# Sixteen sequences through two attention stages: the looped steady slots written out with constant waits

## The chip, the core and the metric

The kernel runs on one core of a Trainium2 chip. A core has five engines with an instruction stream each: TensorE (matrix products; its weight loads are shown apart), VectorE, ScalarE, GpSimd and SyncE, which here only starts transfers. They meet through semaphores: an instruction raises one when it ends, another waits until it has reached a value. The metric is the device time of one execution in microseconds, a median over runs.

## The reference

For each of 16 sequences (512 positions, width 128, 16 heads of 8):

```
xn = layernorm(x)
q, k, v = heads(xn Wq + bq), heads(xn Wk + bk), heads(xn Wv + bv)
o = merge(softmax(q k' / sqrt 8) v) Wo + bo                       # "own" attention, 512 keys
rq = heads(o Wrq + brq); rk, rv from the past: 2 blocks of 256 keys, the same for all sequences
r = mean over the 2 blocks of merge(softmax(rq rk' / sqrt 8) rv)  # "past" attention
gate = sigmoid([o, r] Wg + bg);  s = o (1 - gate) + r gate
g = silu(((silu(xn Wgate') * (xn Wup')) Wdown'))                  # weights are dequantized integers
out = x + s * g
```

## The kernel before

Each sequence goes through two **stages**, "own" and "past", of 64 tiles each (16 heads by 4 blocks of 128 queries). A tile takes two passes. The first computes the scores with queries on the partitions (a maxima tile, line 682, into one of three PSUM banks MX), and VectorE reduces each to its row maximum (line 840). GpSimd splits the maxima into two parts (lines 1008, 1010), TensorE transposes them into Z, and SyncE writes them as an extra lane of the stacked queries. The second pass computes the scores transposed with the maximum subtracted (a score tile, line 697, into one of three banks SC), ScalarE takes the exponential (line 757), and TensorE weighs the values with it (line 714, four tiles at a time, into bank CT).

Time is cut into **slots** of 16 **beats**. In a slot, TensorE runs the second pass of one stage and, four beats ahead, the first pass of the next stage, tile for tile in turn. One beat is four maxima tiles, four score tiles and one weighing of values, and behind it at most one small task: a projection, a transpose, a step of the feed-forward part, all of which share one PSUM bank, Z, so that each waits until the one before has been emptied (`free_Z`, line 569). Which small task stands in which beat is written out by hand in tables: `first_slots` (7 slots), `odd_slot` and `even_slot` for the steady part, `last_slots` (8). An odd slot holds the exponentials of sequence i's own stage and the maxima of sequence i-1's past stage; an even slot holds the exponentials of that past stage and the maxima of the own stage of i+1. All five engines walk the same tables. "Own" of sequence i and "past" of i-1 thus lie side by side, and sequence i+1 is being prepared in the beats' small tasks.

The steady slots, sequences 3 to 12, are a loop on each engine, five turns of four slots (odd, even, odd, even), since the buffers alternate by the parity of the sequence:

```
def loop_slots():
    i = Count(2, LOOP_FIRST)
    return [odd_slot(i), even_slot(i), odd_slot(i + 1), even_slot(i + 1)]
```

`Count(a, c)` is the number c in the first turn and a more in each further one. `Count.at(turn)` gives a plain number outside the loop, and inside it an expression in the loop's register, so that a wait in the loop is for the value of a register, worked out by an instruction ahead of it. `hold` puts an empty instruction ahead of some operations of the loop on VectorE and GpSimd. The first slot of `last_slots` is again an `odd_slot`, for sequence 13, with three feed-forward steps added at beats 8, 10 and 11 and the row statistics at beat 8, and with constants in all its waits.

Of the kernel before, what the change touches and what calls it, by code (L numbers as in the profile page):

```python
# [66 lines left out]
class Count:  # L67


    def __init__(self, a, c):  # L70
        self.a, self.c = a, c

    def __add__(self, n):
        return Count(self.a, self.c + n)

    def __sub__(self, n):
        return Count(self.a, self.c - n)

    def __mul__(self, n):
        return Count(self.a * n, self.c * n)  # L80

    __rmul__ = __mul__

    def __gt__(self, n):
        assert not (self.c <= n and self.a > 0), "zero in the first turn"
        return self.c > n

    def at(self, turn):
        return self.c if turn is None else turn * self.a + self.c


def stage(kind, i):

    n = i.c if i.a == 0 else None
    if kind == "own":
        return Count(0, n) if n in (0, 1, 2) else Count(0, 2 * n - 2) if n == BATCH - 1 else 2 * i - 1
    if n == 0 or n == BATCH - 3:
        return Count(0, 2 * n + 3)
    return Count(0, 2 * n + 1) if n == BATCH - 1 else 2 * i + 2


def rq_buffer(i):


    return 2 if i.a == 0 and i.c == BATCH - 1 else i.c % 2


def o_buffer(i):

    return 2 if i.a == 0 and i.c in (0, BATCH - 1) else i.c % 2  # L110
# [68 lines left out]
def numbered(*tasks):  # L179

    return {b: (name, Count(0, i)) for i, beats in tasks for b, name in beats.items()}


def listed(*tasks):
    return [(name, Count(0, i)) for name, i in tasks]
# [9 lines left out]
def first_slots():  # L195
    n = lambda i: Count(0, i)
# [6 lines left out]
             stats=(5, n(1))),  # L203

        Slot(None, ("own", n(0)),
# [3 lines left out]
             listed(("load x", 2), ("max own 0", 0), ("stack q", 1), ("stack k", 1), ("store g", 0)), stats=(8, n(2))),  # L209
        Slot(("own", n(0)), ("own", n(1)),  # L210
# [5 lines left out]
        Slot(("own", n(1)), ("own", n(2)),  # L216
# [4 lines left out]
             stats=(0, n(3))),  # L221
        Slot(("own", n(2)), ("past", n(0)),
# [4 lines left out]
             stats=(1, n(4))),  # L227
        Slot(("past", n(0)), ("past", n(1)),
# [4 lines left out]
        Slot(("past", n(1)), ("own", n(3)),  # L233
# [7 lines left out]
def last_slots():  # L241
    n = lambda i: Count(0, i)
    L = BATCH - 1
    a = odd_slot(n(L - 2))
    a.small.update(numbered((L - 1, dict(zip([b for b in range(BEATS) if b not in a.small and b > 2][-3:], ("ffn gate 0", "ffn up 0", "ffn gate 1"))))))
    a.stats = (8, n(L))
    return [
        a,
        Slot(("past", n(L - 3)), ("own", n(L - 1)),
# [5 lines left out]
        Slot(("own", n(L - 1)), ("own", n(L)),  # L255
# [6 lines left out]
        Slot(("own", n(L)), ("past", n(L - 2)),  # L262
# [4 lines left out]
        Slot(("past", n(L - 2)), ("past", n(L - 1)),  # L267
# [4 lines left out]
        Slot(("past", n(L - 1)), ("past", n(L)),  # L272
# [4 lines left out]
        Slot(("past", n(L)), None,  # L277
# [9 lines left out]
LOOP_FIRST = 3  # L287
TURNS = (BATCH - 3 - LOOP_FIRST) // 2


def loop_slots():
    i = Count(2, LOOP_FIRST)
    return [odd_slot(i), even_slot(i), odd_slot(i + 1), even_slot(i + 1)]


def build(nc, x, past, weights, columns, rows, w_gate, w_up, w_down, out):
    with ExitStack() as ctx:
# [137 lines left out]
        def hold(engine, turn):  # L435


            if turn is not None:
                engine.nop(nofuse=True)

        def sum_contexts(e, ops, i, t):
            e.wait_ge(emptied["ctx past"], (4 * i + 4).at(t))
            ops.tensor_tensor(ctx_sum[:], ctx_past[:, 0], ctx_past[:, 1], ALU.add).then_inc(rsum_done, 1)  # L443

        def mix(e, ops, i, t):

            e.wait_ge(emptied["rctxT"], (i + 1).at(t))
# [3 lines left out]
        def gate_product(e, ops, i, t):  # L451
            e.wait_ge(mix_done, (2 * i + 2).at(t))
            e.wait_ge(emptied["gate"], (i + 1).at(t))
            ops.tensor_tensor(diff[:], tanh_g[:], diff[:], ALU.mult).then_inc(gated_steps, 1)
            e.wait_ge(gated_steps, (3 * i + 1).at(t))
            ops.tensor_tensor(diff[:], diff[:], both[:], ALU.add).then_inc(gated_steps, 1)
            e.wait_ge(late_loaded, (32 * i + 32).at(t))
            e.wait_ge(gated_steps, (3 * i + 2).at(t))
# [9 lines left out]
        def _(sp):  # L468
            def load_x(i, t):
                if i > 0:  # L470
                    sp.wait_ge(xn_made, i.at(t))
                src = x[bass.ds(i.at(t), 1)] if t is not None else x[i.c:i.c + 1]
                sp.dma_start(x_in[:], src.rearrange("o (s p) f -> p (o s) f", p=128)).then_inc(x_loaded, 16)
# [8 lines left out]
            def stack_task(name, i, t, dst, kind):  # L482
                if name == "rq" and i.a == 0 and i.c == 0:
                    sp.wait_ge(past_lane_cleared, 1)
                elif i.a == 0 and i.c == 0:
                    sp.wait_ge(lanes_filled, 2)
                sp.wait_ge(split_steps[name], (2 * i + 2).at(t))
                if name == "rq" and rq_buffer(i) == 2:

                    sp.wait_ge(scored, (TILES * (stage("own", i - 1) + 1)).at(t))  # L490
                elif i - 1 > 0:

                    sp.wait_ge(scored, (TILES * (stage(kind, i - 2) + 1)).at(t))
                stack_parts(dst, parts[name], stacked[name])

            def top_task(kind, half, i, t):
                sp.wait_ge(emptied[f"max {kind}"], (2 * i + (half + 1)).at(t))
                dst = stack_q[i.c % 2] if kind == "own" else stack_rq[rq_buffer(i)]
# [3 lines left out]
            def task(name, i, t):  # L502
                p = i.c % 2
                if name == "load x":
                    load_x(i, t)
                elif name == "stack q":
                    stack_task("q", i, t, stack_q[p], "own")
                elif name == "stack k":
                    stack_task("k", i, t, stack_k[p], "own")
                elif name == "stack rq":  # L510
                    stack_task("rq", i, t, stack_rq[rq_buffer(i)], "past")
# [4 lines left out]
                elif name.startswith("max"):  # L516
                    _, kind, half = name.split()
                    top_task(kind, int(half), i, t)
                elif name == "store g":
                    sp.wait_ge(emptied["ffn y"], (i + 1).at(t))  # L520
                    dst = g_d[bass.ds(i.at(t), 1)] if t is not None else g_d[i.c:i.c + 1]
                    sp.dma_start(dst.rearrange("o p s -> p (o s)"), g_new[:]).then_inc(g_stored, 16)
                elif name == "load late":
                    if i.a == 0 and i.c == 0:
                        sp.wait_ge(filled["past T"], 1)
                    sp.wait_ge(g_stored, (16 * i + 16).at(t))
                    if i > 0:
                        sp.wait_ge(out_stored, (16 * i).at(t))
                    src = g_d[bass.ds(i.at(t), 1)] if t is not None else g_d[i.c:i.c + 1]
                    sp.dma_start(g_late[:], src.rearrange("o p s -> p (o s)")).then_inc(late_loaded, 16)  # L530
                    src = x[bass.ds(i.at(t), 1)] if t is not None else x[i.c:i.c + 1]
                    sp.dma_start(x_late[:], src.rearrange("o (s p) f -> p (o s) f", p=128)).then_inc(late_loaded, 16)
                elif name == "store out":
                    sp.wait_ge(emptied["fin"], (i + 1).at(t))
                    dst = out[bass.ds(i.at(t), 1)] if t is not None else out[i.c:i.c + 1]
# [13 lines left out]
            for slot in first_slots():  # L549
                for name, i in slot.sync:  # L550
                    task(name, i, None)
            with sp.Fori(0, TURNS) as turn:
                for slot in loop_slots():
                    for name, i in slot.sync:
                        task(name, i, turn)
            for slot in last_slots():
                for name, i in slot.sync:
                    task(name, i, None)
# [5 lines left out]
        def _(pe):  # L564
            def free_Z(before, t):
# [547 lines left out]
```

## Time and profile before

| | |
|---|---|
| median of 3 runs | 1752.94 us (1752.51 to 1762.63) |
| the profiled execution | 1753.99 us, of which the span from the first to the last instruction is 1752.2 us |
| granted TensorE clock over the span | 0.983 |
| instructions in the span | 33189 |
| the looped stretch | 344.66 to 1385.18 us |

The stretch of a slot is read from the first of its 64 exponentials to the first of the next slot's. The looped slots are the sixth to the twenty-fifth of the 32 with exponentials; the first turn starts with the sixth. In the profile an instruction that works out registers is called FUSED_REGOPS, a wait of its own EVENT_SEMAPHORE, and the loop's closing instruction COMPARE_BRANCH; "issue" is time in which an engine waited for nothing that the profile shows.

### The profile page before, as it was taken

The page shows a single profiled execution, that of the slowest core. Times are in us where ns is not written, and L with a number is a line of the kernel's source. Part 1 is how long each engine was busy: PE and PEld are TensorE (multiplying, and loading weights), DVE is VectorE, ACT ScalarE, POOL GpSimd, SP SyncE. Part 2 cuts the span into 40 slices and gives each one's busy share as a digit, 9 for nine tenths or more (in the row PEclk, how much of TensorE's full clock was granted, in tenths as well). Part 3 has the DMA queues.
Part 4 walks back from the last instruction along what each step waited for, and adds up shares of the span by engine and source line. Part 5 has one row for each costly group of instructions (what it writes and reads, how often), then busy time and mean ns, then how long its engine had stood idle before and what let it go on. Part 6 is the DMA issues. An engine that isn't in the chain of part 4 may idle for free.

```text
span 1752.2 us, 33189 instructions
## 1 busy us (share of the span) xinstructions
PE 1535.3 (88%) x9518; PEld 537.0 (31%) x9518; DVE 1471.2 (84%) x2650; ACT 1255.1 (72%) x2404; POOL 329.2 (19%) x421
## 2 busy tenths in 40 slices
PE   4788898898998989889899898989899888898886
PEld 2222232333332323323333233323333233232332
DVE  5678899989897898979989799878989988889961
ACT  1067787777776777767777677767777777777774
POOL 3201011131202213021121212113031221200110
PEclk9999999999999999999999999999999999999996
DMA  4102131021211312102121211212111132120000
GB/s 126 42 27 57 32 86 28 27 75 28 57 28 33 76 33 64 39 10 75 33 76 33 51 28 33 74 35 62 40 33 52 32 75 51 32 51 17 21 16 24
DMA packets 66809, 79.40 MB, mean 45 GB/s; under 512 B 5440, under 2 KB 37312, under 8 KB 66624
## 3 DMA queue, kind: packets, MB, share of 16 engines
q1 hardware_dynamic: 66624, 77.09, 17.7%
q8 instruction: 97, 1.59, 0.4%
q14 instruction: 88, 0.72, 0.1%
HBM read 14.16 MB, written 8.39 MB: 13 GB/s over the span
## 4 chain that ended last, share of the span: by engine, by line
PE 56%; DVE 32%; issue 9%; DVEq 1%; ACT 1%; SPq 0%; DMA 0%; POOL 0%; ACTq 0%; POOLq 0%
PE MX L682 19%; PE CT L714 17%; DVE top_own L840 12%; DVE top_past L840 11%; PE Z L657 3%; PE Z L659 3%; PE Z L662 3%; PE Z L573 3%; PE SC L697 2%; DVE hT L909 1%; DVE recip L877 1%; DVE hg L905 1%; DVE ctx_past L886 1%; PE Z L629 1%; PE Z L652 1%
## 5 line engine op out<-in xcount | busy, mean ns | idle before, releaser
L757 ACT ACTIVATE probs<-SC 128x512 f32<-128x512 f32 x2048 | 1106.1, 599 | 318.1 <-PE SC L697 310.6
L840 DVE TENSOR_REDUCE top_own<-MX 128x1 f32<-128x512 f32 x1024 | 648.8, 683 | 117.9 <-PE MX L682 113.6
L840 DVE TENSOR_REDUCE top_past<-MX 128x2 f32<-128x512 f32 x1024 | 646.1, 685 | 93.3 <-PE MX L682 87.8
L682 PE MATMUL MX<-stack_k,stack_q 32*128 32x512 f32 x1024 | 306.1, 511 | 48.1 <-DVE top_own L840 32.0
L682 PE MATMUL MX<-stack_rk,stack_rq 32*128 32x512 f32 x960 | 288.6, 495 | 33.7 <-DVE top_past L840 32.2
L697 PE MATMUL SC<-stack_q,stack_k 32*128 32x512 f32 x1024 | 310.2, 497 | 0.0
L697 PE MATMUL SC<-stack_rq,stack_rk 32*128 32x512 f32 x960 | 296.9, 494 | 0.0
L714 PE MATMUL CT<-probs,past_values 128*32 128x512 f32 x2048 | 286.9, 619 | 1.6 <-ACT probs L757 1.2
L714 PE MATMUL CT<-probs,values 128*32 128x512 f32 x2048 | 274.0, 607 | 0.1
L682 PEld LDWEIGHTS MX<-stack_k,stack_q 32*128 32x128 f32 x1024 | 118.1, 187 | 403.4 <-DVE top_own L840 349.5
L682 PEld LDWEIGHTS MX<-stack_rk,stack_rq 32*128 32x128 f32 x960 | 113.5, 181 | 350.2 <-DVE top_past L840 317.4
L697 PEld LDWEIGHTS SC<-stack_q,stack_k 32*128 32x128 f32 x1024 | 120.1, 183 | 0.9 <-ACT probs L757 0.5
L697 PEld LDWEIGHTS SC<-stack_rq,stack_rk 32*128 32x128 f32 x960 | 119.6, 181 | 1.4 <-ACT probs L757 1.2
L799 ACT ACTIVATE tanh_f<-Z 128x512 f32<-128x512 f32 x64 | 38.3, 598 | 78.1 <-PE Z L657 42.1
L573 PE MATMUL Z<-ident,U 128*128 128x128 f32 x384 | 64.2, 291 | 16.8 <-DVE values L865 7.5
L1008 POOL CAST top_parts_past<-top_past 128x64 fp32r<-128x64 f32 x32 | 7.6, 238 | 376.1 <-DVE top_past L840 376.1
L659 PE MATMUL Z<-xnT,wffn 128*128 128x512 f32 x96 | 56.5, 672 | 20.3 <-DVE ctx_past L886 13.5
L764 ACT ACTIVATE U<-CT 128x512 f32<-128x512 f32 x96 | 57.9, 603 | 17.7 <-PE CT L714 17.7
L443 POOL TENSOR_TENSOR ctx_sum<-ctx_past 128x512 f32<-128x512 f32 x15 | 19.1, 1272 | 260.0 <-DVE ctx_past L886 260.0
L657 PE MATMUL Z<-xnT,wffn 128*128 128x512 f32 x96 | 57.2, 680 | 11.7 <-DVE hT L909 8.2
L714 PEld LDWEIGHTS CT<-probs,past_values 128*32 128x32 f32 x2048 | 41.4, 109 | 74.3 <-issue 45.4
L877 DVE RECIPROCAL recip<-Z 128x32 f32<-128x32 f32 x96 | 33.3, 347 | 36.7 <-PE Z L573 36.7
(115 smaller groups left out, 1116.5 us busy)
## 6 DMA issues: line engine op xcount, KB each, us to landing
stack_q<-parts_q SPq DMA_DIRECT2D x64, 256.0 KB, 4.5
stack_k<-parts_k SPq DMA_DIRECT2D x64, 256.0 KB, 4.6
stack_rq<-parts_rq SPq DMA_DIRECT2D x60, 256.0 KB, 4.5
x_in<-x SPq DMA_DIRECT2D x16, 256.0 KB, 2.9
g_d<-g_new SPq DMA_DIRECT2D x16, 256.0 KB, 2.1
g_late<-g_d SPq DMA_DIRECT2D x16, 256.0 KB, 2.8
x_late<-x SPq DMA_DIRECT2D x16, 256.0 KB, 3.0
out<-x_late SPq DMA_DIRECT2D x16, 256.0 KB, 2.3
```

What stands on the lines that cost most here:

```text
L573: last = nc.tensor.transpose(dst[:, st * 128:(st + 1) * 128], src[:, st, :], ident[:])
L657: last = nc.tensor.matmul(Z[:], wffn[:, 0, n * 128:(n + 1) * 128], xnT[:], start=True, stop=True)
L659: last = nc.tensor.matmul(Z[:], wffn[:, 1, n * 128:(n + 1) * 128], xnT[:], start=True, stop=True)
L662: last = nc.tensor.matmul(Z[:], wffn[:, 2, b * 128:(b + 1) * 128], hT[:, b, :], start=(b == 0), stop=(b == NB - 1))
L682: nc.tensor.matmul(MX[BANK[n]][:], qs[rows, group, st * 128:(st + 1) * 128], ks[rows, group, :], start=True, stop=True).then_inc(max_score ...
L697: nc.tensor.matmul(SC[BANK[n]][:], ks[rows, group, st * 128:(st + 1) * 128], qs[rows, group, :], start=True, stop=True).then_inc(scored, 1)
L714: last = nc.tensor.matmul(CT[32 * u:32 * u + 32, :], vals[:, st, FIRST_HEAD[group] + u, :], probs[:, beat % PBUF, u, :], start=(beat % per ...
L757: nc.scalar.activation(probs[:, beat % PBUF, u, :], SC[BANK[n]][:], ACT.Exp, scale=SCALE).then_inc(exp_done, 1)
L764: nc.scalar.activation(U[:, n % 2, :], CT[:], ACT.Copy).then_inc(U_filled[kind], 1)
L799: nc.scalar.activation(tanh_f[:], Z[:], ACT.Tanh, scale=0.5).then_inc(tanh_done[kind], 1)
L840: nc.vector.tensor_reduce(top[kind][:, half, u, :, c, st], MX[BANK[n]][:].rearrange("p (w k) -> p w k", w=MW[kind]), AX_X, ALU.max, negate ...
L877: nc.vector.reciprocal(recip[:], zc[:, :, :, D:D + SLOT + 1:SLOT]).then_inc(recip_done[k2], 1)
```

## The change

The loop goes from all five engines. The tables are walked once, with plain numbers, by `all_slots`; `Count`, `hold`, the turn argument and every `Fori` are gone, and each wait is for a constant. The core of the diff:

```diff
-LOOP_FIRST = 3
-TURNS = (BATCH - 3 - LOOP_FIRST) // 2
-
-
-def loop_slots():
-    i = Count(2, LOOP_FIRST)
-    return [odd_slot(i), even_slot(i), odd_slot(i + 1), even_slot(i + 1)]
+FIRST_PAIR = 3
+
+
+def all_slots():
+    steady = []
+    for n in range(FIRST_PAIR, BATCH - 3):
+        steady += [odd_slot(n), even_slot(n)]
+    return first_slots() + steady + last_slots()
...
-        def hold(engine, turn):
-
-
-            if turn is not None:
-                engine.nop(nofuse=True)
-
...
                 if in_ring(s, n) > 0:
-                    pe.wait_ge(max_taken, in_ring(s, n).at(t))
+                    pe.wait_ge(max_taken, in_ring(s, n))
                 nc.tensor.matmul(MX[BANK[n]][:], qs[rows, group, st * 128:(st + 1) * 128],
                                  ks[rows, group, :], start=True, stop=True).then_inc(max_scored, 1)
...
-            before, pending, U_before = run(first_slots(), None, None, None, None)
-            i = Count(2, LOOP_FIRST)
-            with pe.Fori(0, TURNS) as turn:
-                run(loop_slots(), (before[0], i), ("past", i - 2, BEATS - 1), ("past", 4 * (i - 2) + 3), turn)
-            i = Count(0, LOOP_FIRST + 2 * TURNS)
-            run(last_slots(), (before[0], i), ("past", i - 2, BEATS - 1), ("past", 4 * (i - 2) + 3), None)
+            run(all_slots(), None, None, None)
```

The other engines' code changes in the same way. The operations and their order on each engine stay, apart from these. The end of a turn on TensorE before, from the last beat's tail to the loop's branch; "ISA" is an instruction that works out registers, and the waits of each row are for the semaphores named:

```order
L681 ISA
L682 MATMUL MX<-stack_k,stack_q 128x512 [waits max_taken]
L696 ISA
L697 MATMUL SC<-stack_rq,stack_rk 128x512 [waits exp_done]
L614 ISA
L569 ISA [waits emptied_ffn_gate]
L659 MATMUL Z<-xnT,wffn 128x512 [waits emptied_ctx_past]
L744 REGISTER_ALU
L744 COMPARE_AND_BRANCH
```

The same place in the changed program, with the first tiles of the next slot:

```order
L637 MATMUL MX<-stack_k,stack_q 128x512 [waits max_taken]
L652 MATMUL SC<-stack_rq,stack_rk 128x512 [waits exp_done]
L614 MATMUL Z<-xnT,wffn 128x512 [waits emptied_ctx_past,emptied_ffn_gate]
L637 MATMUL MX<-stack_k,stack_q 128x512 [waits max_taken]
L652 MATMUL SC<-stack_q,stack_k 128x512 [waits exp_done,top_loaded_own]
L637 MATMUL MX<-stack_k,stack_q 128x512 [waits max_taken]
L652 MATMUL SC<-stack_q,stack_k 128x512 [waits exp_done]
```

The four register instructions, the step of the loop's register and the branch are gone; both waits of the feed-forward matmul stand on constants, and the next slot's maxima tile follows it directly.

On TensorE, the first beat of a turn from its first score tile up to the weighing of the past values, before:

```order
L697 MATMUL SC<-stack_q,stack_k 128x512 [waits exp_done]
L681 ISA
L682 MATMUL MX<-stack_k,stack_q 128x512 [waits max_taken]
L696 ISA
L697 MATMUL SC<-stack_q,stack_k 128x512 [waits exp_done]
L705 ISA
L714 MATMUL CT<-probs,past_values 32x512 [waits exp_done]
L714 MATMUL CT<-probs,past_values 32x512 x3
```

The same tiles on TensorE in the changed program:

```order
L652 MATMUL SC<-stack_q,stack_k 128x512 [waits exp_done,top_loaded_own]
L637 MATMUL MX<-stack_k,stack_q 128x512 [waits max_taken]
L652 MATMUL SC<-stack_q,stack_k 128x512 [waits exp_done]
L669 MATMUL CT<-probs,past_values 32x512 [waits exp_done]
L669 MATMUL CT<-probs,past_values 32x512 x3
```

Three register instructions are gone there, and the tiles stand behind one another. On ScalarE, the last beat of a turn before:

```order
L757 ACTIVATE probs<-SC 128x512 [waits scored]
L754 ISA
L756 ISA [waits scored]
L757 ACTIVATE probs<-SC 128x512 [waits beats_done]
L754 ISA
L757 ACTIVATE probs<-SC 128x512 [waits scored]
L754 ISA
L757 ACTIVATE probs<-SC 128x512 [waits scored]
L754 ISA
L757 ACTIVATE probs<-SC 128x512 [waits scored]
L826 REGISTER_ALU
L826 COMPARE_AND_BRANCH
```

The same beat on ScalarE in the changed program, with the copy of CT and a small task in the next slot's first beat behind it:

```order
L707 ACTIVATE probs<-SC 128x512 [waits scored] x3
L707 ACTIVATE probs<-SC 128x512 [waits beats_done,scored]
L707 ACTIVATE probs<-SC 128x512 [waits scored]
L714 ACTIVATE U<-CT 128x512 [waits beats_done]
L707 ACTIVATE probs<-SC 128x512 [waits scored] x2
L727 ACTIVATE xnT<-Z 128x512 [waits filled_xnT]
```

An exponential that waits for two semaphores had one of the waits on a register instruction; now both are for constants and stand at the operation.

## Rows read from the trace of the kernel before

**Rows 1.** Page, part 1: busy us, share of the span, instructions, by engine.

```profile
PE 1535.3 (88%) x9518; PEld 537.0 (31%) x9518; DVE 1471.2 (84%) x2650; ACT 1255.1 (72%) x2404; POOL 329.2 (19%) x421
```

**Rows 2.** Page, part 4: shares of the span in the chain that ended last.

```profile
PE 56%; DVE 32%; issue 9%; DVEq 1%; ACT 1%; SPq 0%; DMA 0%; POOL 0%; ACTq 0%; POOLq 0%
```

**Rows 3.** Windows, the five turns: stretch, length, busy us (instructions), PEclk, DMA share, GB/s.

```profile
344.66:550.95 206.29, 184.99 (x1188) 65.90 (x1180) 182.04 (x329) 156.89 (x300) 41.94 (x52) 1.00 0.19 47
550.95:760.59 209.64, 188.47 (x1190) 66.60 (x1188) 181.87 (x329) 157.07 (x301) 41.95 (x52) 0.98 0.18 46
760.59:969.58 208.99, 187.85 (x1189) 66.30 (x1188) 181.79 (x329) 156.89 (x301) 41.96 (x52) 0.99 0.18 46
969.58:1178.86 209.28, 187.98 (x1190) 66.43 (x1188) 181.84 (x329) 156.87 (x300) 41.94 (x52) 0.99 0.18 46
1178.86:1385.18 206.32, 187.81 (x1194) 66.16 (x1196) 181.63 (x329) 157.06 (x301) 41.95 (x52) 0.99 0.19 46
```

**Rows 4.** Windows, same columns: even, odd, last even slot; after the first back edge.

```profile
603.85:655.58 51.73, 46.31 (x298) 15.85 (x298) 47.56 (x93) 39.73 (x77) 7.72 (x12) 1.00 0.12 29
655.58:705.45 49.87, 45.80 (x304) 16.86 (x300) 43.35 (x73) 38.71 (x75) 13.25 (x14) 1.00 0.26 67
1333.54:1385.18 51.64, 46.31 (x298) 15.95 (x298) 47.48 (x93) 39.76 (x77) 7.72 (x12) 1.00 0.12 29
549.78:555.00 5.22, 5.21 (x16) 1.45 (x16) 1.88 (x3) 1.29 (x3) 0.00 (x0) 0.50 0.02 6
```

**Rows 5.** The loop lines: xcount, ns min/median/max, first and last start.

```profile
L744 PEldq COMPARE_BRANCH  x5: 83/3552/3806, 546.3 to 1383.6; - x5
...
L826 ACTq COMPARE_BRANCH  x5: 40/45/45, 545.7 to 1383.1; - x5
...
L983 DVEq COMPARE_BRANCH  x5: 55/63/63, 545.9 to 1383.3; - x5
```

**Rows 6.** Timeline of TensorE: start us, length; first back edge, fifth pass.

```profile
546.15 1.12 PE L659 MATMUL Z<-xnT,wffn 128*128 128x512 f32 x2 [0.65 <-DVE ctx_past L886]
549.79 0.79 PE L682 MATMUL MX<-stack_k,stack_q 32*128 32x512 f32 x1 [2.51 <-issue]
...
1383.55 1.13 PE L659 MATMUL Z<-xnT,wffn 128*128 128x512 f32 x2 [0.65 <-DVE ctx_past L886]
1384.61 0.50 PE L682 MATMUL MX<-stack_k,stack_q 32*128 32x512 f32 x1
```

**Rows 7.** Timeline of ScalarE: first exponentials of beats 1 and 9, two odd slots.

```profile
1283.67 0.60 ACT L757 ACTIVATE probs<-SC 128x512 f32<-128x512 f32 x1 [1.20 <-PE SC L697]
...
1309.29 0.60 ACT L757 ACTIVATE probs<-SC 128x512 f32<-128x512 f32 x1
...
1385.18 0.60 ACT L757 ACTIVATE probs<-SC 128x512 f32<-128x512 f32 x1 [1.12 <-PE SC L697]
...
1410.64 0.59 ACT L757 ACTIVATE probs<-SC 128x512 f32<-128x512 f32 x1
```

**Rows 8.** TensorE's sequencer, wait lines of maxima tiles and of Z: xcount, ns.

```profile
L681 PEldq FUSED_REGOPS  x1275: 37/37/37, 343.5 to 1381.6; - x183
...
L569 PEldq FUSED_REGOPS  x270: 37/37/37, 345.5 to 1382.4; - x135
L569 PEldq EVENT_SEMAPHORE  x163: 51/51/51, 14.4 to 1745.3; - x163
```

**Rows 9.** Chain by line: last two looped slots; then written-out slots, 1385.18 to 1683.30.

```profile
by line: PE MX L682 19.1%; PE CT L714 16.7%; DVE top_own L840 12.9%; issue 11.3%; DVE top_past L840 10.3%; PE Z L659 3.3%; PE Z L657 3.2%; PE Z L662 2.7%; PE Z L573 1.9%; DVE hT L909 1.8%; DVE recip L877 1.4%; PE SC L697 1.3%; DVE hg L905 1
...
by line: PE MX L682 21.1%; PE CT L714 18.9%; DVE top_past L840 18.2%; DVE top_own L840 11.2%; issue 4.4%; PE Z L573 2.9%; PE Z L662 2.8%; PE Z L659 2.2%; DVE ctx_past L886 1.9%; PE Z L657 1.8%; DVE recip L877 1.7%; DVE hT L909 1.4%; DVE hg 
```

**Rows 10.** TensorE's instruction queue: whole span, and 1385 to 1683.

```profile
q8 instruction: 97, 1.59, 0.4%
...
q8 instruction: 15, 0.25, 0.4%
```

**Rows 11.** Waits, 1385 to 1683: us in total, times, longest us.

```profile
PEld MX L682 <- issue: 9.9, 27, 0.8
```

More of the change, by code:

```diff
@@ L55, with stage @@
 SLOT = D + 1
[L67 to L94, printed above, removed]
+def stage(kind, n):
     if kind == "own":
[L96 to L99, printed above, removed]
+        return n if n in (0, 1, 2) else 2 * n - 2 if n == BATCH - 1 else 2 * n - 1
+    return 2 * n + 3 if n in (0, BATCH - 3) else 2 * n + 1 if n == BATCH - 1 else 2 * n + 2
 def rq_buffer(i):
-    return 2 if i.a == 0 and i.c == BATCH - 1 else i.c % 2
+    return 2 if i == BATCH - 1 else i % 2
 def o_buffer(i):
-    return 2 if i.a == 0 and i.c in (0, BATCH - 1) else i.c % 2
+    return 2 if i in (0, BATCH - 1) else i % 2
 def ring():
@@ L179, in numbered @@
 def numbered(*tasks):
-    return {b: (name, Count(0, i)) for i, beats in tasks for b, name in beats.items()}
+    return {b: (name, i) for i, beats in tasks for b, name in beats.items()}
 def listed(*tasks):
-    return [(name, Count(0, i)) for name, i in tasks]
+    return [(name, i) for name, i in tasks]
 def ffn(*beats):
@@ L195, in first_slots @@
 def first_slots():
-    n = lambda i: Count(0, i)
     return [
@@ L547, in _ @@
             sp.dma_start(x_late[:], past.rearrange("(s p) f -> p s f", p=128)).then_inc(rest_loaded, 16)
-            for slot in first_slots():
+            for slot in all_slots():
                 for name, i in slot.sync:
[L551 to L558, printed above, removed]
+                    task(name, i)
             sp.wait_ge(out_stored, 16 * BATCH)
@@ L574, in transposes, with small_task @@
                 return last
-            def small_task(name, i, before, t):
+            def small_task(name, i, before):
                 kind, n = order(name)
                 done = filled[kind]
-                first = i.a == 0 and i.c == 0
+                first = i == 0
                 if kind == "past k" or kind == "past v":
@@ L717, in weigh_values, with run @@
                 last.then_inc(beats_done, 1)
-            def run(slots, before, pending, U_before, t):
+            def run(slots, before, pending, U_before):
                 for slot in slots:
@@ L822, in _, with take_maxima @@
             act.wait_ge(half_bg_made, 1)
-            run(first_slots(), None, None)
-            i = Count(2, LOOP_FIRST)
-            with act.Fori(0, TURNS) as turn:
-                run(loop_slots(), ("past", i - 2, BEATS - 1), turn)
-            run(last_slots(), ("past", Count(0, LOOP_FIRST + 2 * TURNS - 2), BEATS - 1), None)
+            run(all_slots(), None)
         @block.vector
         def _(dve):
-            def take_maxima(kind, i, s, beat, j, t):
+            def take_maxima(kind, i, s, beat, j):
                 group, st = divmod(beat, ST)
@@ L929, in statistics, with run @@
                 last.then_inc(stats_done, 1)
-            def run(slots, late, t):
+            def run(slots, late):
                 for slot in slots:
```

337 lines of the change are left out of this document (160 added, 177 removed).

## The prediction, made before the changed kernel had run

> **What bounds the kernel now.** I began with the page: TensorE is busy for 88% of the span and VectorE for 84% [rows 1], and the chain of work that ended last is made of TensorE (56%) and VectorE (32%), with 9% "issue", time in which an engine waited for nothing that the profile shows; DMA and SyncE hold 0% of it [rows 2]. So the two engines hand the maxima tiles to each other, and what they lose is lost for good. The change touches only the looped stretch, so the second view is that stretch cut into its five turns [rows 3]. A turn does the same work each time (VectorE is busy for 181.6 to 182.0 us in each), yet the turns take 206.29, 209.64, 208.99, 209.28 and 206.32 us. The first and the last are shorter: the first has no back edge ahead of it, the last none behind it. The slots that lie inside a turn, away from its ends, repeat closely: an even slot takes 51.73 us and an odd one 49.87, and the last even slot, behind which the loop is left, takes 51.64 [rows 4].
>
> **The back edge, which goes.** A turn with no back edge at either end takes 2 x 49.87 + 51.73 + 51.64 = 203.11 us, five of them 1015.55. The five turns took 1040.52 in sum (adding the lengths of rows 3). So four taken back edges cost **24.97 us, 6.24 each**. Where that sits: TensorE's branch instruction at the loop's line lasted 83 ns when it was not taken and 3,552 ns in the median, 3,806 at most, when it was [rows 5]. Around the first back edge the TensorE row that follows the last matmul of the turn starts at 549.79, after 2.51 us of idle time ended by "issue"; at the fifth pass, where the loop is left, the next matmul follows within the same 1.1 us [rows 6]. The rest of the 6.24 is TensorE's clock: from 549.78 to 555.00 it was granted 0.50, the lower of its two levels (1.2 GHz), after that idle time, while in the slots inside a turn it was 1.00 [rows 4]. Half speed for 5.2 us costs up to 2.6 us, and the branch's 3.5 with these 2.6 makes 6.1 of the 6.24. ScalarE's and VectorE's branches take 45 and 63 ns [rows 5], and of the chain their sequencers hold 0% and 1% [rows 2]; I count nothing for them.
> Bounds: at least the branch's own 4 x 3.5 = 14 us come back, if the low clock had another cause; at most the 25.0. I take 25.0, because the first turn's and the last turn's lengths show both halves of the price missing where no back edge lies. Nothing waits just behind that would be late next: a turn's inner slots are the state that is left, and they are in the trace.
>
> **The register instructions, which go too.** In the loop each wait is for a value in a register, and an instruction of 37 ns on TensorE's sequencer works it out just ahead of the matmul: 1,275 of them stand on the maxima tiles' line alone [rows 8], one ahead of nearly every looped maxima tile. Mostly this runs ahead while the engine is busy. It need not always: the bound on the gain comes from the chain, whose "issue" share is 11.3% in the last two looped slots and 4.4% in the written-out slots behind them [rows 9]; 6.9% of 1015.55 us is 70 us. The bound on the other side: where a matmul waits for two semaphores, the loop puts the first wait on the register instruction (37 ns) and the written-out code on one of 51 ns [rows 8]; 270 such on the line that frees Z would lose 270 x 14 ns = 3.8 us.
> Between these ends there is a direct comparison in the trace. The slot after the loop does in its first eight beats exactly what a looped odd slot does, and it is written out with constants. From the first exponential to the one that opens the ninth beat, the looped slot took 1309.29 - 1283.67 = 25.62 us and the written-out one 1410.64 - 1385.18 = 25.46 [rows 7]. That is 0.16 us in 25.62, 0.6%; over 1015.55 us it makes 6.3. Only half a slot is compared, and of one kind, so I take **5 us**.
> ScalarE, VectorE and GpSimd lose the same kind of instruction. GpSimd is busy for 19% [rows 1] and absent from the chain, so its part is hidden behind its own waits; VectorE's sequencer holds 1% of the chain [rows 2], and what that is worth is already inside the 25.46. SyncE's transfers get constant addresses; with DMA and SyncE at 0% of the chain I count them at nothing, and if that cover were gone, the wait would show on TensorE's first tiles of a sequence.
>
> **What it adds.** Only code. TensorE's instruction queue moved 97 blocks over the span, and 15 in the 298 us of written-out slots [rows 10], so the looped 1015 us will need some 51. In that written-out stretch the longest unexplained wait of TensorE's weight load on the maxima line was 0.8 us [rows 11]: no block was waited for as at a back edge. Cost: 0. The order of the work on each engine stays what it was.
>
> **Sum.** 1753.99 us for the profiled execution (span 1752.2 and 1.8 around it) - 25.0 - 5.0 = 1724.0. The median of the runs is 1.05 us below that execution, so I predict **1723 us**, 1.7% less. A measurement of this kernel tells about 1% from no change.
>
> **Rivals.**
> *The register instructions matter more.* For it: the "issue" shares of rows 9; the chain runs through TensorE's sequencer, and a tile that waits there delays the scores behind it. Against: the eight-beat comparison. If a fifth to a half of the 70 us were real, 14 to 35 us come on top of the 25: 1752.94 - 25 - 14 = 1714 down to 1693.
> *The branch is cheap and the idle time belongs to something else* at the turn's end, for instance to the first tile's wait for stacked operands, which stays. Then only branches of some 0.1 us each go, and the register part: 1752.94 - 0.4 - 5 = 1747.5, no change that a measurement tells. For it: the idle time is put down to "issue", thus to no known releaser, and the other engines' branches are as short as that. Against: the fifth pass does the same work, is not taken, and has no gap [rows 6], and TensorE's branch row itself is 3.5 us long.
> The Trainium skill's "Advanced Engine Details and Errata", section Control Flow Timing, gives a compare-and-branch at about 108 ns and so stands on the side of this rival; by it four back edges would be worth 0.4 us. ScalarE's and VectorE's rows fit it, TensorE's taken branch (3,552 ns in the median) does not, and the measurement decides.
> *Slower: straight code starves.* Every block of code is now new, where TensorE reaches a block's end faster than before. If each of the 51 blocks exposed its transfer, 1.2 us (0.4% of 16 engines' 1752 us shared by 97 packets [rows 10]), that is +61 us: 1723 + 61 = 1784. It decides from 30 / 51 = 0.6 us a block. For it: at a back edge TensorE does stand still for 3.5 us before code that is new to it. Against: the 298 us of written-out code took 15 blocks with no such gap [rows 10, 11].
>
> **How the numbers follow.** Forecast (25 from the back edges, 3.8 lost to 11 gained in the waits): 1717 to 1732, chance 0.66. Register instructions worth 14 to 35: 0.22. Branch cheap: 0.05. Starving code: 0.04; 0.03 for what I do not see, split between same and slower. The range reaches from 1700, which takes in two thirds of the second case, to 1733: about 0.8. The cheap branch and the starving code lie above it. Faster by over 1% (under 1735.4): 0.66 + 0.22 + 0.01 = 0.89. Within 1%: 0.05 + 0.01 = 0.06. Slower: 0.05.
>
> **What the profile after would show.** Right: no idle time on TensorE over 1 us between the sixth and the twenty-fifth slot of exponentials, a granted clock of 1.00 throughout them, turns of some 202 to 203 us with VectorE still busy for about 182 in each, and an "issue" share of the chain near 4%. The odd slots at about 49.6 and the even ones at 51.5 would confirm the small term; slots well under that, with VectorE's idle time in an odd slot (49.87 - 43.35 = 6.5 us now [rows 4]) falling, would show that the register instructions were dearer than I say. Gaps of over 1 us on TensorE every 16 to 20 us, at no fixed place in a slot, would show starving code. What would make me wrong from outside these cases: a clock that falls where the engine never rests, or gaps that return at the old turn boundaries with another releaser.

## The result: 1726.88 us, 1.6% less, and the profile after

The changed kernel took **1726.88 us** in the median of five runs (1725.36 to 1736.25), beside 1754.00 us for the kernel before in as many (1752.51 to 1762.63): a ratio of 0.9843, with a 95% interval of 0.9807 to 0.9879. That is 3.9 us above the forecast of 1723 and inside the range of 1700 to 1733.

The execution that was profiled is the longest of the five, 1736.25 us with a span of 1734.2; the spans of the other four were 1723.3 to 1724.3. So the profile has to be read by stage before any sum is made. First its page, which answers to [rows 1, 2, 10]: busy us by engine, the chain's shares by engine, and TensorE's instruction queue.

```profile
PE 1506.0 (87%) x9518; PEld 514.4 (30%) x9518; DVE 1472.5 (85%) x2650; ACT 1249.5 (72%) x2404; POOL 327.9 (19%) x421
...
q8 instruction: 76, 1.25, 0.3%
...
PE 57%; DVE 37%; issue 5%; ACT 0%; SPq 0%; DMA 0%; POOL 0%; DVEq 0%; ACTq 0%; POOLq 0%
```

The matmuls and reductions are the same in number, "issue" fell from 9% of the chain to 5%, and TensorE's instruction queue moved fewer blocks than before (76 against 97), though the code is longer. The copies with registers, the first experiment below, moved 89: so 8 of the 21 blocks are what the loop fetched again, two for each back edge, and 13 are the register instructions that are gone.

The windows of the written-out stretch that was looped before, cut where the turns were cut (columns as in [rows 3]), then one odd and one even slot, to be laid beside [rows 4]:

```profile
346.37:548.74 202.37, 179.46 (x1192) 61.29 (x1192) 182.05 (x329) 155.67 (x300) 41.74 (x52) 1.00 0.19 47
...
1155.63:1357.97 202.34, 179.47 (x1192) 61.32 (x1194) 182.04 (x329) 155.69 (x301) 41.74 (x52) 1.00 0.19 47
...
649.89:699.24 49.35, 44.80 (x304) 15.81 (x304) 43.37 (x73) 38.38 (x75) 13.19 (x14) 1.00 0.27 67
598.11:649.89 51.78, 44.86 (x298) 14.81 (x297) 47.64 (x93) 39.46 (x76) 7.70 (x12) 1.00 0.12 28
```

All five stretches now take 202.27 to 202.37 us, where the turns took 206.29 to 209.64. The ends, 346.37 and 1357.97, give 1011.60 us against 1040.52: **28.9 us came from here**, no less than the whole gain of the medians (27.1). The clock stood at 1.00 throughout. An odd slot is 0.5 us shorter than before (49.87), an even one is not shorter at all (51.73).

At a former turn's end the timeline of TensorE (start, length, [idle before]) answers to [rows 6]; the idle time is the usual wait for VectorE, and the next maxima tile follows at once (the longest idle time of TensorE in the whole stretch is 0.89 us):

```profile
547.15 1.10 PE L614 MATMUL Z<-xnT,wffn 128*128 128x512 f32 x2 [0.81 <-DVE ctx_past L832]
548.17 0.50 PE L637 MATMUL MX<-stack_k,stack_q 32*128 32x512 f32 x1
```

And the waits of TensorE's weight load in the written-out stretch (us in total, times, longest), which answer to [rows 11]. What is left on the maxima line is VectorE's pace; the longest wait there that nothing explains is 0.8 us, as in the slots that were always written out:

```profile
PEld MX L637 <- DVE top_own L786: 211.0, 290, 1.0
...
PEld MX L637 <- issue: 29.4, 70, 0.8
```

Why the profiled execution was longer: the last slot of exponentials, which the change does not touch. Its window in the kernel before, and then in the changed one:

```profile
1683.29:1733.49 50.20, 43.74 (x235) 14.20 (x235) 14.71 (x31) 36.90 (x72) 8.10 (x8) 0.87 0.06 18
```

```profile
1656.11:1715.33 59.22, 52.84 (x235) 16.07 (x235) 14.70 (x31) 37.36 (x72) 8.09 (x8) 0.68 0.05 15
```

VectorE has little left to do there (14.7 us). In both, TensorE's granted clock falls to the lower level (1.2 GHz) within the slot and stays there to its end: 37 us into it in the trace of before, 21 us into it here, and the slot is 9.0 us longer. Without that the execution would have stood at 1736.25 - 9.0 = 1727.2 us, beside the median of 1726.88. Eleven of the kept traces have this slot as it is here: in nine it took 48.9 to 52.9 us, and in two 59.2 us, this one and that of the same kernel run again. Why the clock falls so early in these two stays open. The first slots vary with the clock too: the third took 50.63 us here, 50.6 to 50.7 in seven more of the thirteen traces, 52.2 in two, and 48.3 in three, of which the kernel before is one.

### The profile page after: what moved, and what is told of

The parts are those of the page before. It is cut to its first block, busy times and chain, and to the rows that moved or that the text cites. A ratio compares the mean times of both kernels' runs of the same rounds, so it can differ in the third digit from the quotient of the medians.

```text
span 1734.2 us, 26420 instructions
## 1 busy us (share of the span) xinstructions
PE 1506.0 (87%) x9518; PEld 514.4 (30%) x9518; DVE 1472.5 (85%) x2650; ACT 1249.5 (72%) x2404; POOL 327.9 (19%) x421
## 4 chain that ended last, share of the span: by engine, by line
PE 57%; DVE 37%; issue 5%; ACT 0%; SPq 0%; DMA 0%; POOL 0%; DVEq 0%; ACTq 0%; POOLq 0%
PE MX L637 19%; PE CT L669 17%; DVE top_own L786 14%; DVE top_past L786 12%; PE Z L528 4%; PE Z L614 3%; PE Z L612 3%; PE Z L617 3%; DVE ctx_past L832 2%; DVE hT L855 2%; DVE hg L851 2%; DVE recip L823 1%; PE SC L652 1%; PE Z L584 1%; PE Z L607 1%
## 5 line engine op out<-in xcount | busy, mean ns | idle before, releaser
L652 PE MATMUL SC<-stack_q,stack_k 32*128 32x512 f32 x1024 | 304.9, 497 | 0.0
L652 PE MATMUL SC<-stack_rq,stack_rk 32*128 32x512 f32 x960 | 288.3, 495 | 0.0
L669 PE MATMUL CT<-probs,past_values 128*32 128x512 f32 x2048 | 281.5, 622 | 1.2 <-ACT probs L707 1.2
L652 PEld LDWEIGHTS SC<-stack_rq,stack_rk 32*128 32x128 f32 x960 | 113.9, 182 | 1.5 <-ACT probs L707 1.2
L947 POOL CAST top_parts_own<-top_own 128x32 fp32r<-128x32 f32 x32 | 6.7, 209 | 304.5 <-DVE top_own L786 304.5
```

Source lines behind the costliest of these rows:

```text
L652: nc.tensor.matmul(SC[BANK[n]][:], ks[rows, group, st * 128:(st + 1) * 128], qs[rows, group, :], start=True, stop=True).then_inc(scored, 1)
L669: last = nc.tensor.matmul(CT[32 * u:32 * u + 32, :], vals[:, st, FIRST_HEAD[group] + u, :], probs[:, beat % PBUF, u, :], start=(beat % per ...
```

## The experiments

In all of them the kernel before ran beside the others on the same chip, with medians of 1754.2 to 1755.7 us. The first three ask which part of the change holds the gain, the next five what a back edge is made of, the last three what the last slot costs.

### The back edge alone, on all engines

The body is laid down five times, and the register is counted up between copies; every wait is still for a register's value.

```diff
-            with pe.Fori(0, TURNS) as turn:
+            for turn in copies(pe):   # regs_mov 0; yield snap(r); regs_alu r += 1
```

> The loop's body stands five times in a row, with no branch; each wait is still for a register, worked out by the same 3,560 instructions on TensorE and their like elsewhere. Theory (four taken back edges cost 25 us, the register instructions 4): 1753.5 - 25 = 1728.5 us, in 1726 to 1732; the last two looped slots take 49.9 and 51.7 us as before, with no gap at their ends. Rival (the register instructions are the dear part): 1745 us or more.

Measured: 1731.59 us (1729.82 to 1734.61), ratio 0.9866 [0.9845, 0.9886]. Windows of an even slot, an odd slot and the whole stretch, and TensorE's instruction queue:

```profile
599.35:651.07 51.72, 46.27 (x298) 15.84 (x299) 47.58 (x93) 39.72 (x77) 7.72 (x12) 1.00 0.12 29
651.07:700.95 49.88, 45.80 (x304) 16.88 (x300) 43.35 (x73) 38.72 (x75) 13.26 (x14) 1.00 0.26 66
346.29:1362.51 1016.22, 921.08 (x5944) 327.11 (x5940) 909.24 (x1641) 784.07 (x1501) 209.82 (x260) 1.00 0.19 47
...
q8 instruction: 89, 1.46, 0.3%
```

The slots are those of the loop to 0.01 us, and the gaps are gone: 1040.52 - 1016.22 = 24.3 us for the four back edges. The registers are the rest, 1016.22 - 1011.60 = 4.6 us.

### TensorE's loop alone kept

```diff
 # sp, act, dve and pool:
-            run(first_slots(), ...) / with act.Fori(0, TURNS) as turn: run(loop_slots(), ..., turn) / run(last_slots(), ...)
+            run(all_slots(), None, None)
```

> The reverse: TensorE alone keeps the loop with its register waits, the other four engines are written out. Theory: TensorE's back edge and the low clock behind it stay whole, 1750 to 1754 us. Rival (the engines' branches add up, each its share): 1738 to 1746 us.

Measured: 1754.92 us, ratio 0.9998 [0.9986, 1.0011]. TensorE's loop line (ns min/median/max):

```profile
L744 PEldq COMPARE_BRANCH  x5: 83/3377/3672, 546.3 to 1383.7; - x5
```

Writing out four of the five engines is worth nothing as long as TensorE loops; the stretch, 1040.64 us, is that of before.

### TensorE's loop alone written out

> TensorE alone is written out with constants; the other four engines keep the loop and its back edges. Theory: TensorE's own gap goes, but VectorE and ScalarE still wait for code behind their branches; in the trace before, VectorE's first instruction behind its branch came some 2.9 us after it, so that with TensorE no longer later than that, 4 times 2 to 3 us stay: 1727 + 8 to 12 = 1735 to 1739 us. Rival (TensorE's back edge is all of it, the others hide): 1727 to 1730 us. Second rival (the register instructions of the other engines matter): over 1740.

This is the same edit on TensorE, with the other four left in their loops. Measured: 1733.56 us (1729.69 to 1739.59), ratio 0.9866 [0.9846, 0.9887], a little under the range expected. Windows of the slot behind a former turn's end, two clean slots, and the slot at the next turn's end; then VectorE's timeline at a turn's end:

```profile
551.90:603.22 51.32, 46.25 (x300) 16.42 (x300) 43.49 (x73) 38.71 (x75) 13.24 (x14) 0.97 0.25 65
603.22:655.04 51.82, 44.94 (x298) 14.84 (x294) 47.62 (x93) 39.66 (x76) 7.70 (x12) 1.00 0.12 29
655.04:704.46 49.42, 44.87 (x304) 15.82 (x300) 43.37 (x73) 38.75 (x75) 13.23 (x14) 1.00 0.26 67
704.46:756.63 52.17, 45.48 (x302) 14.98 (x294) 47.52 (x92) 39.69 (x76) 7.70 (x12) 1.00 0.11 29
```

```profile
552.44 1.29 DVE L842 TENSOR_REDUCE top_own<-MX 128x1 f32<-128x512 f32 x2 [1.81 <-issue]
```

Two things are to be seen. The clean slots (49.42 and 51.82) are already those of the changed kernel, so the register term is TensorE's alone (the empty instructions of `hold` are still there on VectorE and GpSimd). And the other engines' back edges do cost something, now that TensorE no longer stands still over them: VectorE waits 1.81 us for nothing that the profile shows, TensorE then idles twice, for 0.64 and 0.78 us, its clock falls behind that, and the stretch is 1021.82 us, 10.2 more than written out (8 to 12 were expected), 2.55 a back edge. In the kernel before this lay wholly under TensorE's own stop.

### A rest of the same length, and no branch

The changed kernel, in which TensorE waits at the four former turns' ends for a chain of small memsets on GpSimd that starts with the slot's last feed-forward task.

```diff
+                    if slot.rest:
+                        pe.wait_ge(rested, 14 * slot.rest)      # 5 in the short form
...
+                elif name == "rest":
+                    pool.wait_ge(filled["ffn up"], nth("ffn up 2", i + 1))
+                    ... 14 times: nc.gpsimd.memset(idle[:], 0.0).then_inc(rested, 1)
```

> The written-out kernel, with TensorE held at the four places where the back edges were, with no branch: GpSimd clears a small tile 14 times in a chain, some 2.5 us, and TensorE waits for it before the slot's first maxima tile. Theory (a rest of that length also brings TensorE's clock down, and the low clock is part of a back edge's price): each rest costs 5 to 6 us, 1727 + 20 to 24 = 1747 to 1751 us, with a granted clock of 0.5 behind each. Rival (the clock behind the back edge fell for another reason, a rest costs its own length): 1727 + 10 to 12 = 1737 to 1739 us.

> The same with 5 clearings, a rest of some 1 us. Theory: such a rest leaves the clock at 1.00 and costs about its own length, 1727 + 4 = 1730 to 1732 us. Rival (any rest lowers the clock): over 1736 us.

Measured, long: 1748.30 us (1737.55 to 1754.62, twelve runs), ratio 0.9957 [0.9935, 0.9979]; short: 1731.10 us (1729.50 to 1740.46), ratio 0.9873 [0.9844, 0.9903]. The long rest: TensorE's timeline, then windows of the slot with the rest, the slot behind it, and the stretch of low clock between them:

```profile
548.36 0.79 PE L643 MATMUL MX<-stack_k,stack_q 32*128 32x512 f32 x1 [2.28 <-POOL idle L1007]
```

```profile
494.78:549.26 54.48, 45.29 (x298) 14.92 (x298) 47.71 (x93) 39.47 (x77) 9.10 (x26) 0.99 0.11 27
549.26:600.44 51.18, 47.23 (x304) 16.41 (x308) 43.43 (x73) 38.61 (x74) 13.18 (x14) 0.95 0.25 64
...
547.80:554.60 6.80, 6.24 (x32) 2.09 (x32) 4.12 (x7) 4.21 (x8) 0.33 (x4) 0.50 0.00 0
```

The short rest: the same two slots at its first place, and the slot behind its third:

```profile
496.85:549.61 52.76, 44.99 (x298) 14.81 (x298) 47.71 (x93) 39.47 (x76) 8.20 (x17) 1.00 0.12 28
549.61:598.98 49.37, 44.91 (x305) 15.86 (x308) 43.35 (x73) 38.42 (x75) 13.18 (x14) 1.00 0.26 67
...
956.15:1006.45 50.30, 46.35 (x305) 16.23 (x308) 43.43 (x73) 38.49 (x74) 13.19 (x14) 0.97 0.26 66
```

So an idle time of 2.3 us on TensorE brings the low clock without any branch. Over the four places the long rest added 2.7, 2.4, 2.7 and 2.7 us to its own slot and 1.8, 0.9, 0.8 and 2.8 us to the next: 2.6 + 1.6 = 4.2 us each in the mean, short of the 6.24 of a back edge and of the 5 to 6 expected. The part that differs from place to place is how long the clock stays low, and the wide spread of the runs goes with it (mean granted clock 0.987 in the shortest run, 0.973 in the longest). The profiled execution is one of the shorter ones (1741.37 us), so the median in the expected range does not show that a rest costs 5 to 6 us: whether the longer executions lost their time at the four places or in the last slot cannot be read from this trace. The short rest costs its 0.97 us, and brought the low clock once in four.

### The back edge announced ahead

```diff
-            with pe.Fori(0, TURNS) as turn:
+            with nc.Fori(0, TURNS, engines=[pe.engine], hint_back_edge=True) as turn:   # and so on all five
```

> The loop stays on all engines with its register waits, and one instruction at the head of each turn names the loop's closing branch beforehand, so that the code at the branch's target can be fetched ahead. Theory (at a taken back edge TensorE waits for code): the 3.5 us branch falls under 0.5 us, the clock stays at 1.00, and the time is 1753.5 - 25 + 4 times 0.3 = 1728 to 1733 us. Rival (the wait at a turn's end is the branch itself, or another engine's work): 1748 us or more, with the gap in place.

Measured: 1745.01 us (1743.87 to 1750.29), ratio 0.9945 [0.9926, 0.9964]: neither case. TensorE's loop line, its timeline at the first back edge and at the loop's exit, and windows of the slot ahead of that back edge, the slot behind it, and the slot of the exit:

```profile
L744 PEldq COMPARE_BRANCH  x5: 88/343/389, 548.0 to 1369.2; - x5
```

```profile
549.50 1.05 PE L714 MATMUL CT<-probs,past_values 128*32 128x512 f32 x5
551.58 1.05 PE L714 MATMUL CT<-probs,past_values 128*32 128x512 f32 x3 [1.02 <-issue]
...
1373.20 0.79 PE L697 MATMUL SC<-stack_q,stack_k 32*128 32x512 f32 x1 [2.52 <-issue]
```

```profile
497.88:549.59 51.71, 46.23 (x297) 15.89 (x296) 47.55 (x93) 39.72 (x77) 7.70 (x12) 1.00 0.12 29
549.59:601.45 51.86, 47.22 (x304) 17.22 (x308) 43.36 (x73) 38.70 (x75) 13.24 (x14) 1.00 0.25 64
...
1370.74:1429.19 58.45, 50.69 (x311) 17.34 (x315) 46.28 (x84) 40.30 (x76) 17.56 (x20) 0.94 0.23 57
```

The branch is down to 0.34 us and its gap has vanished (51.71 is a clean even slot). But 2 us later, in the midst of a row of eight matmuls, TensorE waits again for nothing that the profile shows, and the slots behind the back edges are 1.9 to 2.4 us longer than 49.9 at full clock, 2.05 in the mean. That is a second wait, which in the kernel before lies in the stretch of low clock. It stands at each of the four back edges: there the eight matmuls take 3.5 to 4.0 us in the kernel before, and here an idle time of 1.0 to 1.6 us parts them. And the announced edge is not taken at the exit: there the engine stops for 2.52 us and the clock falls, and the slot takes 58.45 us instead of 52.4. Sum: 1726.9 + 4 (registers) + 4 x 2.05 + 6.0 = 1745.1.

### The loop's code begun at a block of the instruction queue

```diff
-            with pe.Fori(0, TURNS) as turn:
+            with nc.Fori(0, TURNS, engines=[pe.engine], head_slot={pe.engine: 0}) as turn:
```

> The loop as before, but TensorE's loop begins at the start of a block of instructions instead of inside one. In the trace before, TensorE ran dry a second time 1 to 2 us behind a back edge. Theory (that second wait is for the next block, since the branch lands inside a block and uses it up before the next one is there; it is part of the 6.24 us): it goes, 4 times 1.5 to 2.5 us, 1745 to 1749 us. Rival (the 6.24 us are the branch and the low clock alone, as the prediction summed them): no change, 1753 to 1756 us.

Measured: 1750.26 us (1748.54 to 1754.01, twelve runs), ratio 0.9973 [0.9957, 0.9989], between the two cases. TensorE's timeline behind the first back edge, in the kernel before and then here:

```profile
549.79 0.79 PE L682 MATMUL MX<-stack_k,stack_q 32*128 32x512 f32 x1 [2.51 <-issue]
...
551.00 3.76 PE L714 MATMUL CT<-probs,past_values 128*32 128x512 f32 x8
```

```profile
552.43 0.79 PE L682 MATMUL MX<-stack_k,stack_q 32*128 32x512 f32 x1 [3.15 <-issue]
...
553.59 1.94 PE L714 MATMUL CT<-probs,past_values 128*32 128x512 f32 x8
```

At the same low clock the same eight matmuls take 1.94 us here and 3.76 before: the second wait, 1.8 us, is gone. At the other three back edges it is the same (1.93 to 1.94 us), and so it is behind the first long rest, where no branch was (1.94 us). Part is given back: the four first gaps are 2.99 us long in the mean (2.86 to 3.15), and were 2.76 (2.51 to 2.94). The two slots around a back edge take 4.85 us more than clean ones in the mean (6.15 before, read the same way), so 1.3 us a back edge came back and not the 1.5 to 2.5 expected.

With the hint as well:

> The kernel before with its loops hinted at the back edge (as in the hinted loop, 1745.0 us) and TensorE's loop body beginning at a block's start as well. Theory (the 1.95 us that each slot after a hinted back edge still loses is the wait for the loop's second block, which a full first block covers): odd slots after the back edges fall from 51.8-52.3 to about 50.2 us, the exit still costs 6.0 us, and the time is 1745.0 less 4 x 1.6 to 2.0 = 1737-1739 us. Rival (the second wait has another cause, or the alignment only moves it): 1744-1746 us, with slots of 51.8-52.3 behind the back edge as before.

Measured: 1742.08 us (1738.22 to 1748.31), ratio 0.9925 [0.9902, 0.9948]; the theory's time was too low. TensorE's loop line; windows of the slot behind the third back edge, of the slot ahead of the fourth, of the slot behind it, and of the exit:

```profile
L744 PEldq COMPARE_BRANCH  x6: 88/2071/2292, 344.6 to 1377.8; - x6
```

```profile
964.75:1021.49 56.74, 53.79 (x305) 18.93 (x308) 43.28 (x73) 39.04 (x75) 13.27 (x14) 0.83 0.23 58
1123.07:1176.20 53.13, 46.52 (x294) 16.12 (x294) 47.76 (x93) 39.76 (x77) 7.71 (x12) 1.00 0.12 28
1176.20:1226.11 49.91, 46.23 (x305) 17.08 (x308) 43.15 (x73) 38.70 (x75) 13.27 (x14) 1.00 0.26 66
1379.35:1432.78 53.43, 47.27 (x310) 16.25 (x310) 46.19 (x84) 39.98 (x76) 17.59 (x20) 1.00 0.24 62
```

Where the clock held (49.91), the second wait is gone as expected. But the announced branch, where taken, now lasts 1.9 to 2.3 us instead of 0.34 to 0.39 (the row's six take in the one at the exit and one of 0.33 us ahead of the loop), so the idle time is back at the edge, and in three of four places the clock fell behind it, once for 20 us (the slot of 56.74). The exit costs 1.0 us here and not the 6.0 expected. Why the branch is longer when the loop begins at a block's start was not settled.

### The last slot

The changed kernel, with three matmuls of 32 rows in each beat from the seventh on in the last slot, into maxima banks that are free by then; nobody reads them.

```diff
+                            elif E and b >= 6 and j < RING:
+                                warm_tile(b, j)   # matmul(MX[j][:], stack_rq[2][rows, 0, 0:128], stack_rk[rows, 0, :])
```

> The written-out kernel with three matmuls per beat added in the last slot of exponentials, from its seventh beat on, where there are no maxima tiles; they write the idle MX banks and nobody reads them. Theory (the 9 us by which the profiled execution of the changed kernel exceeds its other runs is TensorE's clock falling in that slot, where it has little work): no run over 1728, a median of 1721 to 1725 us, clock 1.00 in that slot. Rival (the added matmuls lengthen the beats, or the clock falls all the same): 1727 us or more, with the same spread.

Measured: 1722.72 us (1718.93 to 1727.20), ratio 0.9812 [0.9784, 0.9840]. The window of the last slot:

```profile
1653.42:1703.67 50.25, 44.92 (x265) 14.78 (x265) 14.72 (x31) 36.91 (x72) 8.10 (x8) 0.87 0.07 18
```

The time is as expected, the clock is not: it fell 37 us into the slot, as in the kernel before, and the slot is as long as there (50.20). To compare it with the changed kernel on one chip, both ran again:

> The changed kernel itself once more, beside the next kernel on the same chip. Theory: median 1726-1728 us, single runs up to some 10 us above where the clock falls to 1.2 GHz early in the last exponential slot, as in its profiled execution (1736.25).

> The changed kernel with the unread matmuls in the last exponential slot, on the same chip as the changed kernel itself. Theory (they keep the clock at 2.4 GHz to the end of that slot): median 3-5 us below the changed kernel, no run more than 5 us above its median. Rival (the earlier difference was between chips or runs): within 1 us of it, with the same outliers.

Measured: the changed kernel 1731.04 us (1723.22 to 1734.50), ratio 0.9853 [0.9825, 0.9881]; with the unread matmuls 1721.99 us (1716.86 to 1728.49), ratio 0.9814 [0.9785, 0.9843]. Windows of the last slot, without them and then with them:

```profile
1653.85:1713.01 59.16, 52.76 (x235) 16.04 (x235) 14.71 (x31) 37.37 (x72) 8.10 (x8) 0.68 0.05 15
```

```profile
1656.88:1702.69 45.81, 40.30 (x265) 13.90 (x265) 14.71 (x31) 36.84 (x72) 8.10 (x8) 1.00 0.07 20
```

Thirty matmuls more, and the clock stayed at the higher level (2.4 GHz) to the slot's end: 45.81 us, 3 us less than the shortest of the eleven traces without them (48.9) and 13 less than this one of the long kind. Only one of the two traces with them shows it, so that they hold the clock up each time is not shown. The times speak for them: of the eleven runs of the changed kernel in both calls four lie above 1733 us, of the eleven with the unread matmuls none lies above 1729; the medians of all eleven are 1727.0 and 1722.0 us. The changed kernel came out 3 us above the range expected for it, and the difference of 9 us on one chip is larger than expected, since three of the six runs there lie above 1733. One of the three was traced and has the long last slot; the other two have the same mean granted clock, 0.982, and are taken to be of its kind. The expectation that no run would lie 5 us above its median was missed by one (1728.49). The intervals of the two ratios still overlap a little in the second call.

## Why the prediction held, point by point

**The back edges, 25.0 us: right.** They measured 24.3 us where the registers were kept, in one execution of each kernel. That TensorE's decides is shown by the pair of one-engine runs: nothing for writing out the other four, most of the gain for TensorE alone.

**What a back edge consists of: wrong in its division.** I put 3.5 us down to the branch and up to 2.6 to the low clock, and these made 6.1 of the 6.24 by luck. The runs give three parts. The idle time ahead of the first tile is 2.5 to 2.9 us, not 3.5, and a rest of that kind cost 2.6: the branch begins while matmuls are still in the queue. The low clock that follows is worth 1.6 us in the mean where nothing else is in its way, and 0.8 to 2.8 in single places, in the one execution with long rests that was traced; there as in the trace of before, TensorE had the low clock for 24 us in all over the four places. The rest, 1.8 to 2.05 us, is a second wait some 2 us behind the edge, which I had taken for the low clock, though the trace of before shows it in eight matmuls that last 3.76 us. Together 2.6 + 1.6 + 1.9 = 6.1, a sum over three kernels. The lower bound of 14 us would have needed the low clock to come from elsewhere; the rest without a branch shows that it comes from the idle time. The bound was also too high for that case: it took the branch's row, 3.5 us, for idle time, and 4 x 2.6 is 10.4.

**The other engines' back edges at nothing: right for this change, and only as cover.** With TensorE written out they would have cost 2.55 us each; their branch rows of 45 and 63 ns say nothing of the wait behind the branch. The trace of before had it: the next instruction on VectorE's sequencer starts 2.9 us behind its first branch, on ScalarE's 2.6 us, both within TensorE's 3.4.

**The register instructions, 5.0 us: the sum right, the place wrong.** They were worth 4.6 us against the copies with registers, and 4.0 against the turns without back edges (1015.55 - 1011.60). I expected a quarter of a microsecond in every slot (49.6 and 51.5); it was 0.5 in each odd slot and -0.06 in each even one (49.37 and 51.79). My eight-beat comparison was of an odd slot, and I spread it over both kinds; it was also too low for an odd slot (twice 0.16), so that the sum came out near is luck in part. Even slots have more work for VectorE, whose idle time there stayed as it was (51.73 - 47.56 = 4.17 before, 51.78 - 47.64 = 4.14 after), while TensorE's grew; in odd slots VectorE's fell from 6.52 to 5.98. That the even slot goes at VectorE's pace is read from these rows and was not tried by itself. The 70 us of the "issue" share were never there to be had: the share fell to 5.0% in the stretch, and the time by 0.4%.

**The code that it adds, 0: right.** The stretch took 47 blocks (51 foreseen), with no unexplained wait over 0.8 us on the maxima line.

**The sum.** 30.0 us foreseen, 28.9 measured in the stretch. The median lies 3.9 above the forecast: 1.1 from the stretch, another 1.1 because the median that I started from was the lowest of several (1752.94, then 1754.00 and up), and the rest from a spread that I did not price. The five slots ahead of the stretch and the last slot run at a clock that differs between executions: the stretch begins at 343.8 to 348.7 us in the thirteen traces, and in two of them the last slot falls to the low clock early and takes 9 us more. I had named a clock that falls outside my cases as what would make me wrong; it did, and the range was wide enough.

**The rivals.** Dearer register instructions (from 14 us) and a cheap branch fell with the copies run, which took 24.3 us away with every register instruction kept. The Trainium skill's "Advanced Engine Details and Errata", section Control Flow Timing, gives some 108 ns for a compare-and-branch; in this trace TensorE's branch comes near that where it is not taken (83 ns) and not where it is (3.4 to 3.8 us), so the measurement decides. Starving code fell with the profile after.

## What to carry to other kernels

Price a loop by its turns: the difference between a turn with a back edge and one without is what the loop costs, and it holds more than the branch instruction does (here 6.24 us, of which the gap in the trace shows 2.5 to 2.9). Where one engine sets the pace, only its back edge counts, until it is gone; then the next engine's shows. And read the time by stage on each side before crediting a change with the whole difference, since a stage that it does not touch (here the last slot, with 48.9 to 59.2 us for the same work) can differ by as much as the terms of the sum.

## What the runs showed of the hardware that I had not expected

- A taken back edge stops TensorE twice: at the branch, and again some 2 us later (1.0 to 1.6 us of idle time in the hinted loop, 1.8 us within eight matmuls in the kernel before). Beginning the loop at a block's start removes the second stop and lengthens the first by 0.2 us in the mean.
- An announced back edge took 0.34 to 0.39 us instead of 3.4 to 3.8 in one placing of the loop, and 6.0 us were lost at the exit, where the edge is not taken; in another placing it took 1.9 to 2.3 us, and the exit lost 1.0.
- VectorE's branch row is 63 ns, but it stood still for 1.81 us at the turn's end when TensorE no longer did.
- Idle times of 2.3 to 3.2 us on TensorE in the looped stretch and at its exit came with the clock's lower level each time, which began within them or up to 1.2 us behind. Below that it varied: one of four idle times of 0.85 us brought the lower level (the short rest), three of 1.4 to 1.5 us did (the aligned loop with the hint), and one of 1.56 us did not (the hinted loop). How long the clock stayed low differed from place to place in one execution.
- With matmuls that nobody reads in a stage with little work, the median of eleven runs was 1722.0 us instead of 1727.0. The stage itself took 45.81 and 50.25 us in the two traces with them, 48.9 to 59.2 in the eleven without.
